# 32 more products without a reader on TensorE in the experts' stage of layer 0

## What was changed

Eight products without a reader are added ahead of TensorE's waits for the experts' weights and numbers, six after the first group's first products, and two in every group's step behind the turn, nine steps in all: 8 + 6 + 18 = 32.

```diff
             mm.then_inc(ids_mm, 1)
+            keep_warm(8, ps[3][:, 0:P])
             pe.wait_ge(f0_w, 64)
             pe.wait_ge(experts_set, BP + 1)
...
                 turn_x(q, n, m)
+                keep_warm(2, ps[0][:, (1 - u) * 512:(1 - u) * 512 + P])
                 second_product(g - 1, 1 - u, of, (0, 1))
                 first_product(g, u, m)
                 second_product(g - 1, 1 - u, of, (2, 3))
...
             keep_warm(10, ps[3][:, 0:P])
             turn_x(0, 0)
             first_product(0, 0)
+            keep_warm(6, ps[3][:, 0:P])
             with pe.Fori(0, LASTG // 4) as i:
```

## The computation

```python
idx = jnp.argmax(gates, axis=1)
h = jnp.einsum('nc,ech->neh', x, W1) + b1[None]
h = jnp.take_along_axis(h, idx[:, None, None], axis=1)[:, 0, :]
h = jax.nn.gelu(h, approximate=False)
o = jnp.einsum('nh,ehc->nec', h, W2) + b2[None]
o = jnp.take_along_axis(o, idx[:, None, None], axis=1)[:, 0, :]
o = o * scores[:, None]          # scores = max of the gates
```

## Where the time went without the edit

| what | before |
|---|---|
| median of 3 runs | 800.17 us (798.03 to 803.12) |
| profiled execution: its time, its span | 797.21 us, 795.5 us |
| mean granted TensorE clock over the span | 0.938 |
| TensorE matmul busy | 715.6 us (90%), 14919 instructions |
| VectorE, ScalarE, GpSimd busy | 627.8, 476.1, 580.8 us |
| gathers of layer 0's tiles | x39 |

### One profiled run, no edit

One profiled execution on the slowest core, in us unless ns is written; L12 is line 12 of the kernel. 1 busy time (PEld: TensorE's weight loads), 2 busy tenths in 40 slices (PEclk: granted clock), 3 DMA queues, 4 the chain that ended last, 5 costly groups with the idle time before them and its releaser, 6 DMA issues.

```text
span 795.5 us, 34226 instructions
## 1 busy us (share of the span) xinstructions
PE 715.6 (90%) x14919; PEld 657.6 (83%) x14920; DVE 627.8 (79%) x1033; ACT 476.1 (60%) x768; POOL 580.8 (73%) x433
## 2 busy tenths in 40 slices
PE   6678788777899999999999999999999999777998
PEld 5357587767799989899999989899989899776897
DVE  6594645479799989899998999999999999766215
ACT  5674233328765756686686778667667776631940
POOL 6631377267899998889998988888888889722750
PEclk9695689989999999999999999999999999966999
DMA  8401324310520000000000000000000000070128
GB/s 331 194 28 54 124 77 103 67 38 9 149 83 13 7 7 7 10 7 8 7 7 7 20 3 3 17 3 4 2 17 4 3 17 18 16 266 14 50 73 289
DMA packets 33583, 42.89 MB, mean 54 GB/s; under 512 B 4000, under 2 KB 25648, under 8 KB 32928
## 3 DMA queue, kind: packets, MB, share of 16 engines
q1 hardware_dynamic: 29856, 33.99, 12.6%
q0 software_dynamic: 3296, 6.76, 3.2%
q10 hardware_dynamic: 288, 0.01, 0.0%
HBM read 26.65 MB, written 14.09 MB: 51 GB/s over the span
## 4 chain that ended last, share of the span: by engine, by line
PE 65%; DVE 11%; issue 8%; ACT 6%; POOL 5%; DMA 4%; POOLq 0%; DVEq 0%; ACTq 0%; SPq 0%
PE psum L1918 16%; PE psum L1973 6%; PE psum L1951 6%; PE psum L2018 6%; PE psum L2009 4%; PE psum L1966 3%; PE psum L1980 3%; PE psum L1988 3%; DMA arena<-h_rows,route 2%; PE psum L1708 2%; ACT arena L1076 2%; PE psum L1959 2%; PE psum L2276 2%; ACT arena L1086 1%; PE psum L1777 1%
## 5 line engine op out<-in xcount | busy, mean ns | idle before, releaser
L1918 PE MATMUL psum<-hT,w_qkv 128*128 128x128 f32 x1408 | 173.6, 280 | 4.7 <-ACT hT L930 1.9
L1918 PEld LDWEIGHTS psum<-hT,w_qkv 128*128 128x128 f32 x1408 | 164.1, 194 | 8.2 <-ACT hT L930 2.1
L619 POOL TENSOR_TENSOR arena<-arena,small 128x1024 f32<-128x1024 f32 x56 | 106.0, 1914 | 38.9 <-DVE small L1462 38.8
L598 POOL TENSOR_TENSOR arena<-arena 128x1024 f32<-128x1024 f32 x56 | 106.7, 1905 | 6.9 <-ACT arena L973 6.6
L584 POOL TENSOR_TENSOR arena<-arena 128x1024 f32<-128x1024 f32 x56 | 106.5, 1903 | 0.1
L1455 DVE TENSOR_REDUCE small<-arena 128x16 f32<-128x1024 f32 x60 | 73.0, 1217 | 10.7 <-ACT arena L962 8.9
L623 POOL TENSOR_TENSOR arena<-arena 128x1024 f32<-128x1024 f32 x28 | 65.9, 2353 | 10.4 <-DVE arena L1482 10.0
L1443 DVE TENSOR_REDUCE small<-psum 128x16 f32<-128x1024 f32 x60 | 72.7, 1213 | 0.0
L1449 DVE TENSOR_TENSOR arena<-psum,small 128x1024 f32<-128x1024 f32 x60 | 70.4, 1212 | 0.1
L942 ACT ACTIVATE arena<-psum 128x1024 f32<-128x1024 f32 x28 | 28.7, 1025 | 67.5 <-PE psum L1918 67.5
L560 POOL DMA_INDIRECT arena<-h_rows,route x39 | 39.6, 1016 | 39.7 <-issue 37.8
(11 more groups left out here) (334 smaller groups left out, 1639.1 us busy)
## 6 DMA issues: line engine op xcount, KB each, us to landing
y_rows<-hT SPq DMA_DIRECT2D x8, 512.0 KB, 6.5
arena<-in_L_W_rows SPq DMA_DIRECT2D x2, 2048.0 KB, 10.3
arena<-y_rows SPq DMA_DIRECT2D x8, 512.0 KB, 7.9
o_rows<-arena SPq DMA_DIRECT2D x9, 256.0 KB
x_sb<-in_x_rows SPq DMA_DIRECT2D x4, 512.0 KB, 6.2
arena<-in_L_W_rows SPq DMA_DIRECT2D x2, 1024.0 KB, 9.9
arena<-in_W_in_rows SPq DMA_DIRECT2D x4, 512.0 KB, 14.4
arena<-in_W_out_rows SPq DMA_DIRECT2D x4, 512.0 KB, 9.3
```

Of the source, the lines that this page charges most:

```text
L598: pool.tensor_tensor(x3, x3, lr[:, tile_of(t) * 32 + k * H:tile_of(t) * 32 + k * H + H].unsqueeze(2).to_broadcast([P, H, D]), ALU.mult).th ...
L619: pool.tensor_tensor(z4, z4, r3.unsqueeze(3).to_broadcast([P, 8, 2, CH]), ALU.mult).then_inc(done, 1)
L1918: mm = pe.matmul(ps[bank][:, p * P:(p + 1) * P], w_qkv[:, j * HD + p * P:j * HD + (p + 1) * P], hT[:, at:at + P], start=True, stop=True)
```

## Forecast, written ahead of the run

GpSimd's gathers were taken to pace layer 0's experts, and TensorE to set the stage's end from group 7 on. Clock -1.2 and added products +1.1 summed to about -0.1 us: 800.0 us, range 797.5 to 803.0.

## Timing with the edit

Change in run time: +0.71%.

The change made the kernel slower by 0.71%: the ratio of its time to that of before is 1.0071, 95% interval 1.0052 to 1.0089; the medians of 20 runs each are 806.41 us (802.53 to 812.12) and 800.85 us (796.33 to 803.74), 5.6 us apart. The forecast was 800.0 us with a range up to 803.0. Of all runs told here one, of 814.94 us in the last experiment, lies over 1.5% above the fastest of its kernel, counts as slow and is left out of its ratio.

What follows compares the result with a forecast made beforehand.

Steps and rivals of the forecast that it cites:

- GpSimd's gathers pace the stage: Layer 0's experts: GpSimd issues gathers about 1.3 us apart, so a group's four take about 5.2 us.
- the first eight products fall into a gap: Before the first group's data: the eight products fit a 3.11 us gap of TensorE and cost 0.
- The six products delay group 1 by 1.5 to 2.8 us: Behind group 0's products: the delay drains at 0.4 us a step, its rest vanishing in the 1.88 us gap before group 7.
- The clock stays high before group 7: Group 7's step: with the gap shortened to about 1 us, TensorE's clock probably stays high, -1.2 us.
- Two products in each of the last three steps: End of the experts' stage: 3 x 0.49 us, less about 0.4 of hidden waits, +1.1 us.
- Later stages are untouched.: Everything behind layer 0's experts: the change adds no time there.
- The forecast's own way to a slower end: Before group 7: the clock falls and the early delay has not drained; 1.5 to 3 us more, about 803 us.

Runs made afterwards that it cites:

- the last experiment: The kernel before with 40 products of 32x32x8 in TensorE's early idle stretches, moving the code behind by 160 instructions: 809.31 us, ratio 1.0059.

## Looking back

### Why the prediction was wrong

The forecast was 800.0 us and no change beyond 797.5 to 803.0. The main cause of the 5.6 us (0.71%) that were measured is not the added work but the room that it takes in TensorE's instruction stream. The 24 products that the diff adds to the code move everything behind them by 96 instructions, and layer 1's scan, a long unrolled run of short products, then meets the borders of its 16,384-byte code blocks at other places, where it stands still for longer. With the added products shrunk to 32x32x8, so that the code stayed as long but next to no work was left, the kernel was still slower by a ratio of 1.0081 (1.0055 to 1.0107). With the kernel before and nothing but 24 such small products in waits near its start it was 1.0071 (1.0040 to 1.0101). With the whole change and 40 small products more, which fill the shift up to one block of 256 instructions, it was 1.0008 (0.9979 to 1.0037): the work alone costs nothing that shows.

Point by point:

- *GpSimd's gathers pace the stage, and the first eight products fall into a gap.* Right. TensorE's first turn came at 98.84 us instead of 98.58, after 2.84 us of waiting for its gather.
- *The six products delay group 1 by 1.5 to 2.8 us, and the slack before later groups swallows it.* Right: 2.4 us in the first pair of profiles, and group 5 waited for its gather again.
- *The clock stays high before group 7, worth -1.2 us.* It stayed high, but that was no gain of the change. From 135 to 140 us it was granted at 1.00 instead of 0.67 (2.4 GHz throughout), with 1.38 us of idle time ahead instead of 1.88, and the group's step took 4.51 us instead of 5.70. In a second profile of the kernel before, though, the clock was at 1.00 there too, after 1.70 us of idle time, and the step took 4.44 us.
- *Two products in each of the last three steps add 1.1 us.* Too much for the first of them: that step took 4.51 us with them, as against 4.49 for an unhindered one without; they filled waits between the engines. The last group then waited 1.29 us for its gather, which the forecast had not in its sum. It had read from one profile that TensorE sets the end of the stage from group 7 on; in the second profile of the kernel before the last group waited 1.71 us as well, so the gathers set it. Forecast -0.1 us for the stage, measured +0.5 in one pair of profiles and -0.15 in the other: that the stage comes out even was right, by terms that the second profile does not bear out.
- *"Later stages are untouched."* This is the step that failed. It looked at what the stages compute and at when they start, not at where their instructions lie. In the first pair of profiles the lag behind the kernel before was 0.7 us at the second scan step and 8.5 at the last; in the second pair the changed kernel was 2.0 us ahead at the second step and 5.9 behind at the last. On one chip, TensorE's waits without any releaser in the profile ("issue") summed to 17.9 us before and 24.3 us after the change, beside medians of 801.83 and 807.67 us.

The forecast's own way to a slower end, a fallen clock and an early delay that lasts, would have given 803 us by a mechanism that did not occur in this stage.

Later, from about the 205th us on, the granted clock fell to the lower level (1.2 GHz) in the traces of the changed kernel, for instance 0.83 from 205 to 225 us, and stayed at 1.00 in both traces of the kernel before. TensorE had been idle for 2.41 and 2.38 us before it fell, and for 1.91 and 1.30 us where it did not. That is not the main cause: with the block filled up the clock fell there as well (0.91, after 2.26 us) and the time was that of before. Between the second and the sixth scan step that kernel and the one with nothing but the shift by 96 instructions have the same mean clock, 0.98, and yet take 73.49 and 76.95 us. In the changed kernel the clock has a share all the same: it was 0.96 and 0.93 in these steps, and TensorE's busy time 71.97 and 73.24 us instead of 68.50 and 68.84. How much of that the run pays for was not taken apart.

The profiles agree on where the time goes. Between the second and the sixth scan step the kernel before took 70.96 and 71.96 us and the one filled up to a block 73.49, with 0.7 to 3.3 us of waits without a releaser; the five traces with shifted code took 76.01 to 78.37 us, with 4.8 to 6.3 us of such waits. Behind the sixth step they overlap (386.35 to 390.46 against 387.37 to 391.72 us). The waits over the whole scan don't order the kernels (20.3 us with the block filled up, 20.7 in one profile of the changed kernel), and a single wait at the same place varies (0.43 and 2.35 us). So that the shift is the cause is shown by the timed runs; that it acts through waits for code in these few steps is what the traces suggest, and how the 5.6 us divide between those waits and the clock stays open.

### What to carry to other kernels

A change to one stage of a long unrolled kernel also shifts the code of every stage behind it on that engine; ask how many instructions it adds modulo a block (here 256), and whether what follows is a run of instructions short enough to use up a block before the next comes. A difference under 1% from such a change is judged only after a control of equal length: the same number of instructions without the work, or the work with the shift filled up to a block. One profile can mislead a forecast: the fallen clock that this one was built on was there in one of two profiles of the same kernel. A tuned kernel may owe some tenths of a per cent to where its code happens to lie: both other placements tried here, 96 and 160 instructions on, were slower by 0.6 to 0.8%.

### What the runs showed of the hardware

TensorE's code came in transfers of 16,384 bytes, one per 256 instructions, about 5.0 us apart on average in the scan, and in no trace closer than 3.29 us. A run of 64 matrix instructions on 64x64 tiles took 1.16 us with its weight loads, 128 instructions, so such runs use up a block in 2.3 us, less than the 3.3 us; that fits the places of the waits, which stood in or right behind such runs. Nearly all waits ended 1.2 to 1.6 us after a landing, and they were mostly 0.2 to 1.2 us long. The longest, 2.1 to 2.4 us, fell where stores of 4 MB to HBM kept the DMA engines busy (a share of 0.87 to 1.01 from 208 to 220 us); in the kernel before a wait stood in the same stores and took 0.42 and 0.43 us, so whether the stores delay the code stays open; it was not tried. The Trainium skill, "Runtime: NRT & Kernel Launch", section "Instruction fetch mechanics", calls the cost of crossing a block "mostly hidden"; in this kernel 65 to 77% of the some 105 crossings from 180 to 720 us were, and the others (24 to 37 waits, by trace) summed to 13 to 27 us of about 800. Behind the sixth scan step the waits account for nearly all that the time has beyond TensorE's work: its busy time there was 375.4 to 375.7 us in all eight traces, and what is left of the stretch, 11 to 16 us, is little more than the waits' 10 to 16 us.
